# Sixteen gather buffers in place of twelve in a graph-network kernel

## What was changed

The gather buffers and their semaphores `got` become sixteen (`SLOTS`) in place of twelve. Group g uses buffer g % SLOTS wherever `gat` or `got` stands, so POOL's first wait becomes `weighted` of g - 15 in place of g - 11. All else that goes round with RING stays as it was. The buffer `rows` (50 x CW floats in each partition) is given up; at the stream's end portion b of the turned sums goes into gather buffer b, seen as a flat row.

```diff
 RING = 12
+SLOTS = 16
...
-        gat = [sb(f"gat{s}", [P, GROUP, row]) for s in range(RING)]
+        gat = [sb(f"gat{s}", [P, GROUP, row]) for s in range(SLOTS)]
...
-        rows = sb("rows", [P, KR, CW])
...
-        got = [sem(f"got{s}") for s in range(RING)]
+        got = [sem(f"got{s}") for s in range(SLOTS)]
...
+        def rows(b, n):
+
+            return gat[b][:, :, :].rearrange("p j c -> p (j c)")[:, 0:n * CW].rearrange("p (w f) -> p w f", f=CW)
...
-                    sp.dma_start(aggR[:, lo:hi, :], rows[:, lo:hi, :]).then_inc(kept, 16)
+                    sp.dma_start(aggR[:, lo:hi, :], rows(b, hi - lo)).then_inc(kept, 16)
...
-                    wait(g_, weighted, g - RING + 1)
+                    wait(g_, weighted, g - SLOTS + 1)
                     wait(g_, made, g - 4)
                     for j in range(GROUP):
-                        g_.indirect_dma_start(gat[s][:, j, :], None, table,
+                        g_.indirect_dma_start(gat[g % SLOTS][:, j, :], None, table,
...
-                    src = gat[ks][:, :, msg:msg + CW]
+                    src = gat[k % SLOTS][:, :, msg:msg + CW]
...
-                    v.wait_ge(got[s], it * GOT + GOT)
+                    v.wait_ge(got[g % SLOTS], g // SLOTS * GOT + GOT)
...
-                    v.tensor_copy(rows[:, lo:hi, :], psM[b % 2][:, 0:(hi - lo) * CW].rearrange("p (w f) -> p w f", f=CW)).then_inc(taken, 1)
+                    v.tensor_copy(rows(b, hi - lo), psM[b % 2][:, 0:(hi - lo) * CW].rearrange("p (w f) -> p w f", f=CW)).then_inc(taken, 1)
```

More of the change, by code:

```diff
@@ L990, in gather @@
                     g = it * RING + s
-                    wait(g_, weighted, g - RING + 1)
+                    wait(g_, weighted, g - SLOTS + 1)
                     wait(g_, made, g - 4)
                     for j in range(GROUP):
-                        g_.indirect_dma_start(gat[s][:, j, :], None, table,
-                                              bass.IndirectOffsetOnAxis(ap=m["idxR"][:, g * GROUP + j:g * GROUP + j + 1].bitcast(U32), axis=0)).then_inc(got[s], 16)
+                        g_.indirect_dma_start(gat[g % SLOTS][:, j, :], None, table,
+                                              bass.IndirectOffsetOnAxis(ap=m["idxR"][:, g * GROUP + j:g * GROUP + j + 1].bitcast(U32), axis=0)).then_inc(got[g % SLOTS], 16)
                 rounds(g_, gather, GROUPS)
@@ L1142, in weigh @@
                     if i == 0:
-                        v.tensor_copy(m["idxR"][:, bass.ds(k * GROUP, GROUP)], gat[ks][:, :, D + 1])
+                        v.tensor_copy(m["idxR"][:, bass.ds(k * GROUP, GROUP)], gat[k % SLOTS][:, :, D + 1])
                     q = (ks % CG) * GROUP
                     w = alpha[ks // CG][:, :, q:q + GROUP]
-                    src = gat[ks][:, :, msg:msg + CW]
+                    src = gat[k % SLOTS][:, :, msg:msg + CW]
                     wait(v, summed, k * 2 - 2)
@@ L1178, in score @@
                         y = act[s % 2]
-                        link(v.tensor_tensor(x[:, :, :], dst3, gat[s][:, :, 0:D], ALU.add))
+                        link(v.tensor_tensor(x[:, :, :], dst3, gat[g % SLOTS][:, :, 0:D], ALU.add))
                         v.sem_inc(took, 1)
@@ L1184, in score @@
                     elif i == 2:
-                        link(v.tensor_tensor(rd[:, :, :], dst3[:, :, 0:4], gat[s][:, :, 68:72], ALU.add))
+                        link(v.tensor_tensor(rd[:, :, :], dst3[:, :, 0:4], gat[g % SLOTS][:, :, 68:72], ALU.add))
                         v.sem_inc(took, 1)
@@ L1188, in score @@
                     elif i == 3:
-                        link(v.tensor_tensor(x[:, :, :], dst3[:, :, 0:D], gat[s][:, :, 0:D], ALU.mult))
+                        link(v.tensor_tensor(x[:, :, :], dst3[:, :, 0:D], gat[g % SLOTS][:, :, 0:D], ALU.mult))
                         link(v.tensor_reduce(rd[:, :, 0:1], x[:, :, :], AX_X, ALU.add))
@@ L1194, in score @@
                     else:
-                        link(v.tensor_tensor(x[:, :, :], dst3[:, :, 0:D], gat[s][:, :, 0:D], ALU.mult))
+                        link(v.tensor_tensor(x[:, :, :], dst3[:, :, 0:D], gat[g % SLOTS][:, :, 0:D], ALU.mult))
                         v.sem_inc(took, 1)
                         link(v.tensor_reduce(rd[:, :, :], x[:, :, :].rearrange("p j (h c) -> p j h c", h=4), AX_X, ALU.add))
-                        v.scalar_tensor_tensor(outp, rd[:, :, :], 0.25, gat[s][:, :, 132:136], ALU.mult, ALU.add).then_inc(scored, 1)
+                        v.scalar_tensor_tensor(outp, rd[:, :, :], 0.25, gat[g % SLOTS][:, :, 132:136], ALU.mult, ALU.add).then_inc(scored, 1)
                 def step(it, s):
```

## The program it belongs to

```
edge_index = stack([src, dst])
x = layernorm(x + gnn0(x, edge_index, edge_attr_64, ...))   # two attention passes, scores also use the edge's 64 attributes
x = layernorm(x + gnn1(x, edge_index, ...))                 # four heads
x = layernorm(x + gnn2(x, edge_index, edge_type_8, ...))    # one matrix per edge type; four softmaxes, their mean is the weight
x = layernorm(x + gnn3(x, edge_index, edge_type_8, ...))    # four heads, keys and values by edge type, a feed-forward after it

# one pass, the first:
m = xl[src] + xr[dst] + edge_attr @ We.T
score = where(m > 0, m, 0.2 * m) @ att
alpha = exp(score - segment_max(score, dst)[dst]); alpha = alpha / (segment_sum(alpha, dst)[dst] + 1e-16)
out = segment_sum(alpha[:, None] * xl[src], dst) + bo
```

## Where the time went without the edit

| what | us |
|---|---|
| median of 3 runs | 14182.52 (14180.42 to 14183.23) |
| the profiled execution | 14194.06 |
| its span, first to last instruction | 14191.9 |
| POOL busy in the span | 7914.5 (56%) |
| TensorE busy | 7473.0 (53%) |
| DVE busy | 6500.3 (46%) |
| mean granted TensorE clock | 0.604 of full speed |

### Profiler output for the unedited kernel

The page is one execution under the profiler, slowest core; times in us unless marked ns, Lnnn a source line. Parts: engine busy times, 40 slices in busy tenths (PEclk is TensorE's granted clock), DMA queues, the critical chain, the costliest instruction groups (busy, mean ns, idle before and its releaser), DMA issues. The chain is left out here.

```text
span 14191.9 us, 152285 instructions
## 1 busy us (share of the span) xinstructions
PE 7473.0 (53%) x38527; PEld 6693.2 (47%) x38527; DVE 6500.3 (46%) x11788; ACT 3576.7 (25%) x4864; POOL 7914.5 (56%) x8083
## 2 busy tenths in 40 slices
PE   0466666545666664455555555545454445545552
PEld 0455555545555554455554434444444335445442
DVE  3255555545555555233333434444444634444454
ACT  0132222212222221222222212222222122222220
POOL 3566666626666662666666425555555166666641
PEclk9566666656666665555555555555555555665665
DMA  2333333333443332222222233333333344333330
GB/s 75 74 91 90 89 89 90 87 54 91 90 90 88 90 90 42 51 50 51 50 51 50 43 121 84 80 81 81 80 82 80 90 111 93 94 92 93 92 75 19
DMA packets 1771915, 1105.74 MB, mean 78 GB/s; under 512 B 1407550, under 2 KB 1452626, under 8 KB 1770610
## 3 DMA queue, kind: packets, MB, share of 16 engines
q1 hardware_dynamic: 1513522, 713.54, 20.0%
q0 software_dynamic: 257568, 382.66, 14.4%
HBM read 1000.14 MB, written 94.92 MB: 77 GB/s over the span
## 5 line engine op out<-in xcount | busy, mean ns | idle before, releaser
L994 POOL DMA_INDIRECT ds_gat<-table_d,idxR x1568 | 1504.2, 959 | 1395.1 <-DVE ds_wtd L1149 772.7
L994 POOL DMA_INDIRECT es_gat<-table_e,idxR x1568 | 1533.9, 978 | 940.4 <-issue 555.6
L994 POOL DMA_INDIRECT as_gat<-table_a,idxR x1568 | 1558.2, 994 | 876.1 <-issue 524.5
L994 POOL DMA_INDIRECT cs_gat<-table_c,idxR x1568 | 1542.1, 984 | 897.7 <-issue 514.6
L994 POOL DMA_INDIRECT bs_gat<-table_b,idxR x1568 | 1558.7, 994 | 853.2 <-issue 514.6
L1259 PE MATMUL bs_psA<-bs_ahot,bs_wtd 128*65 128x128 f32 x3136 | 664.0, 362 | 431.0 <-issue 407.7
L1259 PE MATMUL es_psA<-es_ahot,es_wtd 128*68 128x128 f32 x3136 | 626.9, 377 | 490.0 <-ACT es_psA L1019 284.5
L1259 PE MATMUL as_psA<-as_ahot,as_wtd 128*65 128x128 f32 x3136 | 638.9, 358 | 385.5 <-issue 354.3
L1259 PE MATMUL cs_psA<-cs_ahot,cs_wtd 128*68 128x128 f32 x3136 | 673.2, 399 | 283.3 <-ACT cs_psA L1019 152.5
L1259 PEld LDWEIGHTS es_psA<-es_ahot,es_wtd 128*68 128x68 f32 x3136 | 550.4, 206 | 522.8 <-issue 521.9
L1259 PEld LDWEIGHTS bs_psA<-bs_ahot,bs_wtd 128*65 128x65 f32 x3136 | 521.2, 190 | 545.2 <-issue 543.6
(11 more groups left out here) (732 smaller groups left out, 16625.6 us busy)
## 6 DMA issues: line engine op xcount, KB each, us to landing
ds_dst<-dst_d SPq DMA_DIRECT2D x1568, 34.0 KB
as_rank<-rel_d SPq DMA_DIRECT2D x196, 256.0 KB
as_dst<-dst_a SPq DMA_DIRECT2D x1568, 32.0 KB
as_ea<-in_eaT SPq DMA_DIRECT2D x196, 256.0 KB
bs_rank<-rel_d SPq DMA_DIRECT2D x196, 256.0 KB
bs_dst<-dst_b SPq DMA_DIRECT2D x1568, 32.0 KB
bs_ea<-in_eaT SPq DMA_DIRECT2D x196, 256.0 KB
cs_rank<-rel_d SPq DMA_DIRECT2D x196, 256.0 KB
```

Of the source, the lines that this page charges most:

```text
L994: g_.indirect_dma_start(gat[s][:, j, :], None, table, bass.IndirectOffsetOnAxis(ap=m["idxR"][:, g * GROUP + j:g * GROUP + j + 1].bitcast(U ...
```

## Measured

Change in run time: -3.7%.

The changed kernel takes 13663.78 us (median; 13652.39 to 13671.09), the kernel before, on the same chip, 14185.44 us (14180.42 to 14200.62): a ratio of 0.963 with an interval of 0.9619 to 0.964, 522 us less. The forecast was 13,860, a gain of 324 us. It lies inside the range given for 8 in 10, 13,600 to 14,300, but in the part that was added there for a larger gain.

A forecast was written before the change was run, and what follows sets the result against it. Waiting was taken to bound the kernel, most in stream d, where gather runs hold TensorE's signals. 272 + 54 - 2 = 324 us off the profiled 14194.06 gave 13870, or 13,860 at the median; range 13,600 to 14,300 (8 in 10).

The forecast's parts named there:

- Where d's time goes: Stream d: gather runs hold TensorE's signals, VectorE weighs late, POOL restarts only after that; d takes 370 to 396 us more.
- `made` is always the later one and the 93 waits on `ds_wtd` go: POOL in d: looser wait removes 772.7 us of `ds_wtd` waits; 200 to 450 us of waiting for `made` replace them.
- rival of longer runs: Stream d: under `made` POOL runs into a third group, delaying TensorE's signals; 223 us slower, 14,405; chance 0.21.
- The price of d: 272 us: Stream d: 378 us of rests above e's, less 106 for half of VectorE's extra work; bounds 167 to 378.
- c and e: 54 us out of 0 to 108: Streams c and e: POOL's idle time comes halfway down to that of a and b, 54 us gained.
- a and b: nothing: Streams a and b: `made` already ends most of POOL's rests, so the looser wait gains 0 us.
- Rows in the gather buffers, semaphores: Stream ends: copies into gather buffers cost nothing; POOL clearing four more semaphores a pass costs 2 us (0 to 4).
- No change: Rival: POOL's rest only moves to another wait, as consumers need the same silence; 14,185 us; chance 0.13.
- All of d's wait is gained, 13,410: Rival: POOL paces stream d, so all 772.7 us of waiting go and d falls to 1968 us; chance 0.12.
- The waits of VectorE in d: Lines 1123, 1058 and 1085 in d: still VectorE's largest waits there, but shorter than 1103.9 us in sum.

The follow-up runs named there:

- twelve-buffer run: Kernel before with its twelve buffers, POOL's wait for `made` moved from g - 4 to g - 1: 13551.8 us, ratio 0.9564.

## Looking back

### Why the prediction was right in its sign and wrong in its size

*Where d's time goes.* Right. The ring of run, held signals, late weighing and next run is what the change cut. The trial without gathers shows that the signals come late because of them, and the one with `made` at g - 8 that the weighing as restart brings the long rests back.

*"`made` is always the later one and the 93 waits on `ds_wtd` go".* Right: 341.5 us of waiting for `made` against 17.4 us left for `ds_wtd`, inside the 200 to 450 that I named. The restart "at about 9552 in place of 9561.50" does not follow from the earlier trace rows, though: the signal for that group had come by 9530.00, as the rival of longer runs says.

*The price of d: 272 us, "half of that work can lie beside gathers, half falls into the rests".* This is the step that failed. Between its gathers d gained 410.7 us, and 386.3 with its longer tail; even the bound of 378 was too low. Two things were wrong in it. I took d's 211 us of extra VectorE work to fall half into the rests, 106 us: d's stretch is now only 16 us longer than e's (2330.2 and 2314.0). Its rests are now 357 us against 328 in e and 309 in c, where VectorE works 200 and 420 us less. And I took e as it was then, 434 us beyond its calls, for the floor, though e itself still lost 242.0 us to weighings; the floor is 49 us lower. With these two sizes the sum is 378 + 49 - 16 = 411 us.

*c and e: 54 us out of 0 to 108, "DVE's late signals come back in part".* Mis-sized in the same manner. They gained 61.7 and 44.4 us with their tails, 106 in sum, the upper bound. Hardly any of it came back.

*a and b: nothing.* They gained 15.4 and 14.1 us. The earlier trace rows has 110.1 and 97.0 us of weighing waits there, and I counted none of it.

*The tails.* No term of mine held them. A later weighing allows POOL to be further ahead at the end, and d's tail grew by 24.4 us. So the sum as measured is 411 + 111 + 34 - 34 = 522, where the terms are d, c with e, a with b, and the tails; I had 272 + 54 + 0 - 2. That the wide range held the time is owed to the room it left for a larger gain, not to these terms.

*Rows in the gather buffers, semaphores.* Nothing and 2 us were forecast; without the looser wait the whole remainder of the change is at 1.002, some 24 us on that chip with an interval of 9 to 49. Small, if not quite the 2 us.

*No change.* It said that the consumers need the same silence whichever wait ends the rests. A silence common to all streams does exist, 309 to 357 us, but d was far above it.

*All of d's wait is gained, 13,410.* The step it left out is `made`: of 772.7 us, 341.5 came back as that wait. The Trainium skill's page Perfetto Trace Analysis, section "Optimization Strategy", says that the same gap repeating on the engine that should be saturated can mean too few buffers. The trace had such a gap, and more buffers did shorten it; but the twelve-buffer run shortened it as much, so here the repeating gap told of the signal that ended it, not of memory.

*Longer runs, 14,405.* It was to decide if d's rests fell well below two a chunk. They rose from 96 to 128 for 49 chunks, and runs shrank from 16.2 to 12.2 gathers. With `made` restarting POOL, POOL restarts as soon as one group is through. The run with `made` at g - 8 did get slower than before, but not by this mechanism: its runs are of 16.5 gathers, hardly longer than the 16.2 of before, with the rests decided by the weighing.

*The waits of VectorE in d.* They fell in sum, as forecast, and line 1123 most; I had not seen that the flush would wait more, 541.7 us. d's window, 2330 us, is 30 us under the stretch that I named, and a moved by 21 us where I allowed 20.

### What to carry to other kernels

When an engine that issues gathers stands still for a buffer, look at which signal ends the wait and what had to happen before it; if a prompt signal and a late one guard the same start, arrange that the prompt one is the later in the program's order, by a tighter limit or by more buffers, and try the tighter limit first, since it costs no memory. How far a producer may run ahead was paid here at the end of every stage: five tails fell by 137 us as the leash went from five groups to one, with the pace unchanged. And before pricing a removed wait by a neighbouring stage, ask what that stage is bound by: here five stages with VectorE work of 796 to 1220 us all came to the same 2310 to 2333 us, because hardly any of it was on the path.

### What the runs showed of the hardware

Runs of indirect gathers on POOL go with late signals of TensorE: line 1123 waited 544.9 us in d with them and 6.8 us without, and d fell from 2875 us (with the old wait, on that trial's chip) to 1675. By the semaphore records the signals that come once a chunk rise 9.4 us late (median) in a run and 0.01 us outside, while TensorE's matmuls keep their pace and VectorE's and ScalarE's signals come at once (0.01 us).

The Trainium skill, SBUF — State Buffer, section "Who interferes with whom", has it that only the port pair shared by VectorE and GpSimd makes contention and that TensorE waits for nobody. The trace agrees as far as TensorE's matmuls go, which start 1.7 to 3.3 us apart, first to last of sixteen, with gathers and without. What the prediction derived from that rule, that the runs cost the consumers nothing, fails: the three waits of the earlier trace rows, 1103.9 us in sum, are 146.8 us without gathers. The granted clock in d rose as well, from 0.57 (in the earlier trace rows, and with the old wait on that trial's chip) to 0.69.

The silence that POOL keeps in d, some 1.8 us a group, was 353 to 366 us in sum for five leashes, two numbers of buffers, and six or eight gathers a group, wherever `made` decided. It is not a constant: it was 396 us with sixteen buffers in d alone on the chip with the lower clocks, and 481 us with fourteen buffers, where the weighing ended 58 of the rests.
